# The queue that issues the stores of the weighted pairs: SyncE's or ScalarE's

### What is the reference?

```python
# layer 1, attention over the edges that end in a node
alpha = (q_all[dst] * (k_all[src] + e)).sum(-1) * scale
ex = exp(alpha - segment_max(alpha, dst)[dst])
w = ex / segment_sum(ex, dst)[dst]
agg = segment_sum((v_all[src] + e) * w[:, None], dst)
out = agg + x @ Wskip.T + bskip
# layer 2, weighted sum; edge_values come with the inputs
AX = segment_sum(edge_values[:, None] * X[src], dst)
out = AX @ W.T + b
```

### What does the change do?

The stores of the 224 buffers filled beside the attention are taken out of SyncE's loop and put into ScalarE's, at odd steps `k` from 5 on, behind the copy to `ET` and ahead of the exponentials. ScalarE fills the last quarter of buffer `c` in its step `2c + 4` and issues its store in its step `2c + 5`. The transfer itself, the semaphores and the three buffers are the same. The later stores (layer 2's own stretch) stay with SyncE.

```diff
             def store_pairs(c):

                 sp.wait_ge(s_we, 4 * c + 4)
-                o = (staged if c < PRE_CH else staged2)[c % 3]
+                o = staged2[c % 3]
                 sp.dma_start(bw_d[c // 4][:, HB * (c % 4):HB * (c % 4 + 1)],
                              o.rearrange("m (q c) -> m q c", c=P)).then_inc(s_bst[c % 3], 16)
...
                     load_queries(k)
                 g = k - AHEAD
-                if k % 2 == 1 and (k - 11) // 2 in range(PRE_CH):
-                    store_pairs((k - 11) // 2)
...
+            def store_pairs_beside(c):
+
+                act.wait_ge(s_we, 4 * c + 4)
+                act.dma_start(bw_d[c // 4][:, HB * (c % 4):HB * (c % 4 + 1)],
+                              staged[c % 3].rearrange("m (q c) -> m q c", c=P)).then_inc(s_bst[c % 3], 16)
+
             for k in range(STEPS):
                 if k - 3 in range(GN):
                     act.wait_ge(s_et, k - 2)
                     if k >= 4:
                         act.wait_ge(s_use, k - 3)
                     activation(ET, bank4(5), ACT.Copy).then_inc(s_etc, 1)
+                if k % 2 == 1 and (k - 5) // 2 in range(PRE_CH):
+                    store_pairs_beside((k - 5) // 2)
                 if k - 2 in range(GN):
```

### What does the profiler show before the change?

How to read it: one execution, slowest core, us unless ns; L and a number is a source line. 1 busy time by engine, 2 the same in 40 slices (tenths; PEclk the granted TensorE clock), 3 DMA queues, 4 the chain that set the end, 5 groups by cost and what they waited for, 6 DMA issues and landing times.

```text
span 6116.3 us, 102733 instructions
## 1 busy us (share of the span) xinstructions
PE 5026.9 (82%) x38297; PEld 3500.4 (57%) x38297; DVE 3847.4 (63%) x6119; ACT 2138.8 (35%) x3962; POOL 2072.3 (34%) x2152
## 2 busy tenths in 40 slices
PE   1499999568878888888878878875999998969997
PEld 0366666346666666666666666653555553436665
DVE  5888888556666666666666666646999996430001
ACT  0266666334444444444444444442222220000001
POOL 5122100046666666666666666630000000001110
PEclk6699999789999999999999999997999999879999
DMA  7256655256666666666666666664999999636664
GB/s 201 85 194 210 210 196 189 76 167 179 176 173 180 176 177 175 179 175 179 178 175 175 178 175 174 179 188 118 295 287 292 289 284 257 155 111 206 207 202 128
DMA packets 1256468, 1154.88 MB, mean 189 GB/s; under 512 B 468015, under 2 KB 1149860, under 8 KB 1207060
## 3 DMA queue, kind: packets, MB, share of 16 engines
q1 hardware_dynamic: 1155080, 982.40, 53.4%
q0 software_dynamic: 87488, 151.98, 12.1%
q10 hardware_dynamic: 13407, 13.91, 0.9%
HBM read 691.89 MB, written 468.81 MB: 190 GB/s over the span
## 4 chain that ended last, share of the span: by engine, by line
PE 75%; issue 11%; DVE 7%; ACT 2%; another core or an unknown queue 1%; POOL 1%; DMA 1%; SPq 1%; DVEq 0%; ACTq 0%; POOLq 0%
PE psum L1387 67%; PE psum L1629 4%; PE psum L1609 3%; DVE R L860 3%; DVE H L860 1%; ACT HT L1705 1%; ACT R L1705 1%; POOL R L788 1%; DVE lns L866 1%; SPq L550 1%; PE psum L1509 1%; DMA ACC<-node_sums 0%; POOL ACC L794 0%; DVE ACC L860 0%
## 5 line engine op out<-in xcount | busy, mean ns | idle before, releaser
L1705 ACT ACTIVATE H<-psum 128x512 f32<-128x512 f32 (+1 forms) x752 | 446.9, 597 | 2175.8 <-remote 1374.8
L1387 PE MATMUL psum<-R 128*128 128x98 bf16 (+3 forms) x6858 | 1034.1, 286 | 210.0 <-issue 138.3
L1387 PE MATMUL psum<-R,HT 128*128 128x384 bf16 x6076 | 1084.9, 326 | 59.8 <-DVEq L1376 59.8
L1705 ACT ACTIVATE HT<-psum 98x512 f32<-98x512 f32 (+2 forms) x1527 | 980.8, 681 | 386.6 <-PE psum L1387 306.8
L837 POOL DMA_INDIRECT G<-gather_table,cols_pc x908 | 861.2, 948 | 689.8 <-remote 322.3
L837 POOL DMA_INDIRECT H<-gather_table,cols_pc x896 | 849.5, 948 | 537.6 <-remote 318.0
L1387 PE MATMUL psum<-R,ACC 128*98 128x128 bf16 x10752 | 859.3, 224 | 167.5 <-issue 161.9
L1387 PEld LDWEIGHTS psum<-R,ACC 128*98 128x98 bf16 x10752 | 778.5, 127 | 158.8 <-issue 148.5
L1387 PEld LDWEIGHTS psum<-R 128*128 128x128 bf16 (+1 forms) x6858 | 558.4, 111 | 513.5 <-issue 336.1
L1387 PEld LDWEIGHTS psum<-R,HT 128*128 128x128 bf16 x6076 | 567.0, 97 | 384.0 <-DVEq L1376 60.1
L1387 PE MATMUL psum<-R,l 128*128 128x512 f32 (+2 forms) x1413 | 602.6, 518 | 167.0 <-issue 165.3
(11 more groups left out here) (237 smaller groups left out, 6021.2 us busy)
## 6 DMA issues: line engine op xcount, KB each, us to landing
weighted_blocks<-HT SPq DMA_DIRECT2D x224, 784.0 KB
adjacency_blocks<-HT SPq DMA_DIRECT2D x74, 1568.0 KB, 5.7
ACC<-weighted_blocks SPq DMA_DIRECT2D x74, 1568.0 KB, 13.0
R<-weighted_blocks SPq DMA_DIRECT2D x74, 1568.0 KB, 12.0
HT<-adjacency_blocks SPq DMA_DIRECT2D x50, 1568.0 KB, 6.6
H<-local_dst_pairs SPq DMA_DIRECT2D x113, 512.0 KB
weighted_blocks<-H SPq DMA_DIRECT2D x72, 784.0 KB
R<-attr_parts SPq DMA_DIRECT2D x451, 99.0 KB
```

The costliest lines, as they stand in the source:

```text
L1387: return nc.tensor.matmul(o, lhs_t, rhs, start=start, stop=stop)
L1705: return nc.scalar.activation(o, a, f, **kw)
```

### How long did it take before?

| | before |
|---|---|
| median of three runs, us | 6110.28 (6108.99 to 6113.03) |
| profiled execution, us | 6117.85 |
| its span, us | 6116.3 |
| PE busy | 5026.9 us, 82% |
| DVE busy | 3847.4 us, 63% |
| ACT busy | 2138.8 us, 35% |
| POOL busy | 2072.3 us, 34% |
| DMA, mean rate | 189 GB/s |
| stores of the pairs beside the attention | first 1329.5 us, last 4081.0 us, issued by SP |

### What happened to the run time?

About level: a run takes 0.26% more time than it did.

The kernel after takes 6130.1 us (median of 16 runs, 6121.24 to 6137.81) against 6113.9 us before in the same sessions (16 runs, 6106.73 to 6120.37). The ratio is 1.0026, with a 95% interval of 1.0018 to 1.0034: slower by a quarter of a per cent, 16 us.

A forecast was written before the change was run, and what follows sets the result against it. TensorE was taken to pace the attention's steps, about 6.2 us each. Some 10 us added by ScalarE's issues, less about 5 us of waits that go, gave 6116 us, no difference to speak of, range 6085 to 6165.

The forecast's parts named there:

- The likeliest case: Whole kernel: no difference to speak of, 6116 us; chance of staying within 0.2% was 0.41.
- At worst the exponentials move by 0.47 us, 0.36 us of it is free, which leaves 25 us, likeliest 10: ScalarE's added issues ahead of the exponentials: worst 0.11 us in each of 224 steps, 25 us; likeliest some 10 us.
- The way named for the slow side: ScalarE's issue isn't hidden, TensorE's path lacks slack: half or more of 105 us appears, 6165 us; chance of slower 0.37.
- SyncE is relieved of idle time, and that is worth nothing: SyncE's queue in the attention: 224 issues of 0.468 us removed, all from idle time, so no gain.
- The store comes earlier, so at most 10 us of waits for a buffer go: ScalarE's waits for buffers: store over a step earlier, at most 10 us given back, about 5 us counted.
- TensorE paces the steps: Attention steps, about 6.2 us each: TensorE sets their pace, with 75% of the chain of waits against SyncE's queue's 1%.

### Why was the prediction right in its range and wrong on the reason?

**The number.** The forecast was 6116 us, between 6085 and 6165, with 41% for no change within 0.2%, 37% for slower and 22% for faster. The measured 6130.1 us lies inside the range. The likeliest case didn't come: the kernel is slower by 0.26% (interval 0.18% to 0.34%).

**The main cause of the measured outcome** is the moment at which the 784 KB stores now set out: at the head of odd steps, where SyncE 0.9 us later issues an attribute load (40 KB in pieces of 40 bytes) and, in every other one of them, reads numbers into registers. It is neither the issuing engine nor the queue. With ScalarE issuing at the same place one step later, in even steps, the kernel took 6105.98 us, ratio 0.9979. With SyncE issuing early in odd steps, without ScalarE and without a second queue for the stores, it took 6132.34 us, ratio 1.0020. With the change left as it is and the attribute loads moved to even steps it took 6106.68 us, ratio 0.9991 against the change's 1.0026. By the traces the time itself is lost on TensorE, which does the same matmuls at a lower granted clock in the attention, 0.93 of full speed instead of 0.97.

**"At worst the exponentials move by 0.47 us, 0.36 us of it is free, which leaves 25 us, likeliest 10."** This step of the sum failed. The term is zero: the issue on ScalarE takes 0.31 us and runs beneath ScalarE's copy ahead of it (the one to `ET`). The exponentials start 0.494 us after the start of that copy in both kernels. What costs, the moment of the stores beside SyncE's other work, has no term in the sum, so it was luck that the measured 6130.1 us fell into the range, 14 us from the forecast. The way named for the slow side, the issue not hidden at all, did not happen either.

**"SyncE is relieved of idle time, and that is worth nothing."** Right as far as it goes: nothing was gained there. But the one step that was looked at was a roomy one, and it was taken for all. In the odd step ahead of each row load SyncE is nearly full. After the change the attribute load's issue takes 1.07 to 1.15 us instead of 0.43 us and the reading of numbers behind it 2.18 us instead of 1.14, the queries are issued 4.69 us into the step instead of 2.76, and the next step's put (SyncE's store of a group's sums) is issued 3.14 us after VectorE's addition instead of 0.53. Fewer issues in a queue did not make it quicker. But this lateness is a sign of the collision and not its price: everything that SyncE issues in the attention is issued at least 8.8 us before it is needed, the queries 20.6 us and the sums 26.0 us, and with the attribute loads moved the put was still 1.95 us late at a ratio of 0.9991.

**"The store comes earlier, so at most 10 us of waits for a buffer go."** There was nothing to give back. The prediction took 12.9 us, 17.7 at most, for the landing of these stores; those figures belong to the 148 later loads from the same tensor. In the trace before, the last piece of a store ends 6.3 us after its issue in the median and 8.1 us at most, and ScalarE asks for the buffer 11.6 us after it at the earliest. ScalarE's waits at the copies to the buffers were 4.3 us in all before and 15.8 us after, none of them for a store. The early moment was taken as harmless at worst. It was what cost.

**"TensorE paces the steps."** Right, and it is there that the time goes. In 2740 us of attention TensorE was busy for 2252.5 us after against 2224.1 us before, for slightly fewer matmuls, at a granted clock of 0.93 against 0.97. The lower level was granted for 389 us instead of 184 us. It starts behind pauses: in the 4 us before such a piece TensorE idled 2.3 us (after) and 2.0 us (before), against 0.71 and 0.75 in an average 4 us. TensorE's idle time as a whole even fell, from 521 to 492 us; it lay closer together: 264 us instead of 167 fall in one step of four, the one behind SyncE's late queries. The Trainium skill, "TensorE: Matmul & The Clock Gate", section "HAM oscillation — how this bites in real kernels", describes waits for transfers that return the array to 1.2 GHz, so that the next work starts slow. The trace agrees in that the lower level starts behind idle time, but not in the kind of idle time: here, between 1340 and 4080 us, the pauses are many and short (1.6 us at most before, 1.5 us after), and the profile shows no transfer that TensorE waits for.

**What is shown and what is argued.** That the moment costs the 0.26% is shown: the same stores one step later lose nothing from ScalarE's queue (0.9979) or from SyncE's (0.9995), and at the head of odd steps they lose as much from SyncE's queue (1.0020). That it is the attribute load they collide with rests on the one run with those loads moved, and the kernel before with the same move was not run; a reading of registers in the same steps is lengthened as well. That the loss comes through TensorE's clock is read from traces and from the clock of every execution (0.932 to 0.940 over the whole kernel before, 0.917 to 0.923 after, 0.918 to 0.924 with SyncE storing early in odd steps). No run held the clock fixed, and the clock alone doesn't order the kernels: the fastest one (ScalarE, even steps) stands at 0.929 to 0.933, below the kernel before. Why it is faster stays open. So does what makes TensorE pause closer together when a store sets out in odd steps; it is none of SyncE's transfers. Nor is the cost of the one run settled that doesn't fit: a small transfer of 98 x 512 bytes added on ScalarE in odd steps made 6129.1 us (ratio 1.0016), with puts on time and a clock of 0.96.

The Trainium skill, "DMA: Bandwidth & Descriptors", section "Issuing engines are not separate DMA queues", says that transfers from all engines run on the same 16 DMA engines and interleave, and that spreading the issues saves only the time to issue. The runs agree for odd steps (1.0026 from ScalarE, 1.0020 from SyncE, with intervals that overlap) and don't contradict it for even ones (0.9979 and 0.9995, with intervals that just overlap).

### What carries over to other kernels?

Moving a transfer to another engine's queue also moves it in time, and the second can be all that counts: look at what else is issued in the microsecond behind its new place, above all loads of many small pieces. Judge a queue's slack by its fullest step in the cycle, not by one step or the average, and then look how long before its use each of its transfers is issued: here the queue ran 2 to 3 us late, its tightest transfer had 8.8 us, and no engine was held up by it for more than 2.2 us in all. Read the landing time of a transfer from its own packets, as a view by tensor can mix it with that of other transfers. Before blaming or praising the new queue, shift the transfer by a step in the same queue and put it at the same moment in the old one; here that pair of runs gave 0.9979 and 1.0020.

### What did the runs show of the hardware that was not expected?

- An issue of a transfer on ScalarE (0.31 us) runs beneath the activation ahead of it, at no cost to the next one: the distance stays at 0.494 us over 448 steps.
- The length of an issue isn't a constant of the transfer. The same attribute load took 0.43 us to issue, and 1.07 to 1.15 us with a store of another queue under way; SyncE's reading of four numbers from memory into registers took 1.14 us, and 2.18 to 3.33 us (medians of three kernels) where a store had set out at the head of its step, from whichever queue. SyncE's issue of the pair stores was 0.47 us, ScalarE's 0.31.
- 224 additional transfers of 49 KB, on which no engine's work depends, cost 10.7 us, 0.05 us each.
- TensorE's records run well ahead of its signals. From the start of the last matmul of a group's sum to the event that reports it, the median over 451 steps is 4.19 us in the trace before and 3.35 us in the one after, and VectorE, ScalarE and GpSimd start within 0.3 us of that event. What looks like idle time "remote" ahead of ScalarE's copy to ET ([3.42 us] in the step of the trace before) is this wait for TensorE, not slack that another engine owns.
- TensorE's clock can fall without a long pause. By the records of the trace before, no pause of the matmuls in the attention is longer than 1.6 us, and the lower level was granted 50 times all the same; with less idle time in all, but closer together, it was granted 96 times.
